# Two-batch adaLN attention and int8 product on eight cores: loads, orders, sharing and banks set anew, and the last tile's stores split over two queues

### Which function is being tuned?

```python
# x (16, 512, 512), conditioning (16, 128), mask (512, 512), 16 heads of D = 32
q, k, v = (proj(Wq), proj(Wk), proj(Wv))            # x @ W.T, split into heads
scores = jnp.einsum('bhsd,bhtd->bhst', q, k) * D ** -0.5
scores = jnp.where(mask[None, None, :, :], -jnp.inf, scores)
out = jnp.einsum('bhst,bhtd->bhsd', jax.nn.softmax(scores, axis=-1), v)
out = out.transpose(0, 2, 1, 3).reshape(B, S, E) @ Wo.T
rms = jnp.sqrt(jnp.mean(out * out, axis=-1, keepdims=True) + EPS)
mod = jax.nn.silu(conditioning) @ Wc.T + bc
shift, sc = jnp.split(mod, 2, axis=-1)
xn = out / rms * rms_scale * (1.0 + sc[:, None, :]) + shift[:, None, :]
lhs_scale, rhs_scale = _absmax_scale(xn, (2,)), _absmax_scale(rhs, (0,))
acc = int8(round(xn / lhs_scale)) @ int8(round(rhs / rhs_scale))
return x + acc * lhs_scale * rhs_scale
```

### Which lines change?

The search tables and the written orders of all five engines are replaced. The first load is x0's chunk 0, and `rhs` is loaded ahead of `wo`. ScalarE's small activation, which stood in the middle, is its first instruction. The low parts of x0 and wq chunk 3 and of wv chunk 0 are on GpSimd, and that of wk chunk 3 on VectorE; all of batch 1's output copies are on ScalarE. The banks are grouped in another way, and TensorE's order has the max scores of batch 0 ahead of the values, and the four `rhs_turn` together after the first scores. In the last tile VectorE adds the first half of the residual before it rescales the second half; ScalarE's queue stores the first half and SyncE's the second. The additions of tiles (0,3), (1,1) and (1,2) are on VectorE and those of (0,2) and (1,0) on GpSimd.

```diff
@@ -15,17 +15,18 @@
 
 
 LO = {
-    "dve": (("wq", 0), ("x0", 0), ("x0", 1), ("wq", 1), ("wq", 2), ("x0", 2), ("x0", 3), ("wq", 3), ("wk", 0),
-        ("wk", 1), ("wk", 2), ("x1", 0), ("x1", 1), ("x1", 2), ("wv", 0),),
-    "pool": (("wk", 3), ("x1", 3), ("wv", 2), ("wv", 1), ("wv", 3), ("wo", 1), ("wo", 2), ("wo", 0), ("wo", 3),),
+    "dve": (("x0", 0), ("wq", 0), ("wq", 1), ("x0", 1), ("wq", 2), ("x0", 2), ("wk", 1), ("wk", 0), ("wk", 2),
+        ("wk", 3), ("x1", 0), ("x1", 1), ("x1", 2),),
+    "pool": (("x0", 3), ("wq", 3), ("x1", 3), ("wv", 2), ("wv", 1), ("wo", 2), ("wo", 0), ("wv", 3), ("wv", 0),
+        ("wo", 1), ("wo", 3),),
 }
 OC = {
-    "act": ((0, 1), (1, 3), (1, 2),),
-    "dve": ((0, 0), (0, 2), (0, 3), (1, 0), (1, 1),),
+    "act": ((0, 0), (0, 2), (1, 0), (1, 1), (1, 2), (1, 3),),
+    "dve": ((0, 1), (0, 3),),
 }
...
 RES = {
-    "dve": ((0, 2), (1, 0), (1, 3),),
-    "pool": ((0, 0), (0, 1), (0, 3), (1, 1), (1, 2),),
+    "dve": ((0, 3), (1, 1), (1, 2), (1, 3),),
+    "pool": ((0, 0), (0, 1), (0, 2), (1, 0),),
 }
 RQZ = {
-    "act": ((0,), (1,), (3,),),
-    "dve": ((2,),),
+    "act": ((0,), (3,),),
+    "dve": ((1,), (2,),),
 }
 RC = {
-    "act": ((3,),),
-    "dve": ((0,), (2,), (1,),),
+    "act": ((2,),),
+    "dve": ((0,), (1,), (3,),),
 }
 BANKS = (
-    (("CNB",), ("Q", 1, 0), ("Q", 1, 1), ("Q", 1, 3), ("SC", 0, 0, 0), ("MX", 1, 2, 1), ("SC", 0, 2, 1),
-        ("PV", 0, 2), ("PV", 0, 3), ("SC", 1, 3, 0), ("PV", 1, 2), ("WO", 1, 0), ("QT", 0, 2),),
-    (("K", 0), ("KT", 0), ("V", 0), ("MT", 0), ("SC", 0, 0, 0), ("RSM",), ("MX", 1, 2, 1), ("SC", 0, 2, 1),
-        ("MT", 1), ("PV", 1, 0), ("SC", 1, 3, 0), ("PV", 1, 3), ("WO", 0, 2), ("WO", 1, 3), ("QT", 1, 2),),
...
-    (("K", 1), ("KT", 1), ("V", 1), ("SC", 0, 0, 1), ("SC", 0, 1, 0), ("PV", 0, 0), ("PV", 0, 1),
-        ("SC", 1, 1, 1), ("DEN", 1), ("WO", 0, 1), ("FF", 0, 1), ("QT", 1, 3),),
-    (("CNT",), ("Q", 1, 2), ("SC", 0, 0, 1), ("SC", 0, 1, 0), ("DEN", 0), ("SC", 1, 1, 1), ("PV", 1, 1),
-        ("WO", 1, 1), ("QT", 1, 0),),
...
+    (("Q", 0, 2), ("MX", 0, 0, 0), ("MX", 0, 1, 1), ("KT", 1), ("V", 0), ("MM",), ("RT", 3), ("MX", 1, 2, 0),
+        ("MX", 1, 3, 1), ("SC", 0, 3, 1), ("SC", 1, 1, 0), ("SC", 1, 2, 0), ("SC", 1, 3, 0), ("PV", 1, 3),
+        ("FF", 0, 0),),
+    (("MX", 0, 0, 1), ("MX", 0, 1, 0), ("MX", 0, 2, 1), ("V", 1), ("MX", 1, 1, 0), ("SC", 0, 0, 1),
+        ("MX", 1, 2, 1), ("SC", 0, 2, 0), ("SC", 0, 3, 0), ("SC", 1, 0, 0), ("SC", 1, 1, 1), ("SC", 1, 3, 1),
+        ("WO", 1, 3), ("QT", 1, 0), ("FF", 1, 2),),
+    (("Q", 0, 1), ("MX", 0, 0, 1), ("MX", 0, 1, 0), ("MX", 0, 2, 1), ("MX", 1, 1, 0), ("SC", 0, 0, 1),
+        ("MX", 1, 2, 1), ("SC", 0, 2, 0), ("SC", 0, 3, 0), ("SC", 1, 0, 0), ("SC", 1, 1, 1), ("SC", 1, 3, 1),
+        ("QT", 0, 3), ("QT", 1, 2),),
+    (("Q", 0, 0), ("Q", 1, 2), ("MX", 0, 3, 0), ("MX", 1, 0, 1), ("MT", 0), ("SC", 0, 0, 0), ("SC", 0, 1, 0),
+        ("PV", 0, 0), ("DEN", 0), ("SC", 1, 2, 1), ("WO", 0, 0), ("WO", 1, 1), ("QT", 0, 2), ("FF", 0, 3),
+        ("QT", 1, 3), ("FL", 0),),
+    (("CNB",), ("K", 0), ("KT", 0), ("Q", 1, 1), ("MX", 0, 3, 0), ("MX", 1, 0, 1), ("SC", 0, 0, 0),
+        ("SC", 0, 1, 0), ("PV", 0, 1), ("MT", 1), ("PV", 0, 2), ("PV", 0, 3), ("SC", 1, 2, 1), ("WO", 1, 0),
+        ("FF", 1, 0), ("FL", 1),),
 )
@@ -365,40 +368,39 @@
                     sp.dma_start(out[b, t * P:(t + 1) * P, :], xr[b][:, t, :]).then_inc(stored, 16)
 
                 def last_store(b, t):
-                    for i in range(2):
-                        half = slice(i * E // 2, (i + 1) * E // 2)
-                        sp.wait_ge(residual.of(b, t), residual.count(b, t) + i)
-                        sp.dma_start(out[b, t * P:(t + 1) * P, half], xr[b][:, t, half]).then_inc(stored, 16)
-
+                    half = slice(E // 2, E)
+                    sp.wait_ge(residual.of(b, t), residual.count(b, t) + 1)
+                    sp.dma_start(out[b, t * P:(t + 1) * P, half], xr[b][:, t, half]).then_inc(stored, 16)
+
+                load("x0", 0)
                 load("wq", 0)
-                load("x0", 0)
-                load("x0", 1)
                 load("wq", 1)
                 load_mask()
+                load("x0", 1)
                 load("wq", 2)
                 load("x0", 2)
+                load("x0", 3)
                 load("wq", 3)
-                load("x0", 3)
+                load("x1", 2)
+                load("wk", 0)
+                load("wk", 1)
+                load("wk", 2)
                 load("x1", 0)
-                load("wk", 0)
-                load("wk", 2)
-                load("wk", 1)
                 load("wk", 3)
                 load("x1", 1)
+                load("x1", 3)
+                load("wv", 1)
+                load("wv", 3)
                 load("wv", 2)
-                load("x1", 2)
-                load("x1", 3)
+                load("wv", 0)
                 load_small()
-                load("wv", 3)
-                load("wv", 1)
-                load("wv", 0)
+                load_rhs()
                 load_wo()
-                load_rhs()
-                store_mod()
                 load_residual(1)
                 load_residual(0)
+                store_mod()
+                load_gains(1)
                 load_gains(0)
-                load_gains(1)
                 store(0, 0)
                 store(0, 1)
                 store(0, 2)
...
                 constants()
+                split_lo("x0", 3)
+                split_lo("wq", 3)
+                split_lo("x1", 3)
                 zeroes()
-                split_lo("wk", 3)
-                split_lo("x1", 3)
                 split_lo("wv", 2)
                 split_lo("wv", 1)
-                split_lo("wv", 3)
-                split_lo("wo", 1)
                 split_lo("wo", 2)
                 split_lo("wo", 0)
+                split_lo("wv", 3)
+                split_lo("wv", 0)
+                split_lo("wo", 1)
                 split_lo("wo", 3)
-                output_low(0, 1, 1)
...
             def scalar(act):
+                def first_half_store(b, t):
+                    half = slice(0, E // 2)
+                    act.wait_ge(residual.of(b, t), residual.count(b, t))
+                    act.dma_start(out[b, t * P:(t + 1) * P, half], xr[b][:, t, half]).then_inc(stored, 16)
+
...
+                first_activation()
+                split_hi("x0", 0)
                 split_hi("wq", 0)
-                split_hi("x0", 0)
+                split_hi("wq", 1)
                 split_hi("x0", 1)
-                split_hi("wq", 1)
                 split_hi("wq", 2)
                 split_hi("x0", 2)
+                split_hi("x0", 3)
                 split_hi("wq", 3)
-                split_hi("x0", 3)
                 split_hi("wk", 0)
-                split_hi("x1", 0)
                 split_hi("wk", 1)
                 split_hi("wk", 2)
                 split_hi("wk", 3)
+                split_hi("x1", 0)
                 split_hi("x1", 1)
+                split_hi("x1", 2)
+                keys_left()
+                split_hi("x1", 3)
+                keys_high(0)
                 query_high(0, 0)
                 query_high(0, 1)
-                split_hi("x1", 2)
                 query_high(0, 2)
...
                 turned_copy(1, 2)
                 turned_copy(1, 3)
+                first_half_store(1, 3)
...
             def vector(dve):
                 def constants():
@@ -899,7 +910,6 @@
                         nc.vector.scalar_tensor_tensor(xm[:, b * ST + t, half], bank_of("FL", i)[:, 0:E // 2],
                                                        row_scale[:, col(b, t)], rhs_scale[:, half],
                                                        ALU.mult, ALU.mult).then_inc(rescaled, 1)
-                    for i, half in enumerate(halves):
                         dve.wait_ge(rescaled, n4(b, t) + i)
                         nc.vector.tensor_tensor(xr[b][:, t, half], xm[:, b * ST + t, half], xr[b][:, t, half],
                                                 ALU.add).then_inc(residual.of(b, t), 1)
...
+                split_lo("x0", 0)
+                split_lo("wq", 0)
+                split_lo("wq", 1)
+                split_lo("x0", 1)
+                left_keys()
+                left_count()
+                flag_products()
+                split_lo("wq", 2)
+                at_least_one()
+                split_lo("x0", 2)
                 selectors()
-                split_lo("wq", 0)
-                split_lo("x0", 0)
-                split_lo("x0", 1)
-                split_lo("wq", 1)
-                split_lo("wq", 2)
                 valid_keys()
-                split_lo("x0", 2)
-                split_lo("x0", 3)
-                split_lo("wq", 3)
+                share()
+                split_lo("wk", 1)
                 split_lo("wk", 0)
-                left_keys()
-                split_lo("wk", 1)
-                left_count()
```

(247 more changed lines are left out.)

40 lines of the change are left out of this document (15 added, 25 removed), and 21 rows, old and new, of the table BANKS.

### What does the profiler show before the change?

One profiled execution on the slowest core, in us unless ns is written; L12 is line 12 of the kernel. 1 busy time (PEld: TensorE's weight loads), 2 busy tenths in 40 slices (PEclk: granted clock), 3 DMA queues, 4 the chain that ended last, 5 costly groups with the idle time before them and its releaser, 6 DMA issues.

```text
span 124.8 us, 3037 instructions; the slowest of 8 cores (121.5 to 124.8 us)
## 1 busy us (share of the span) xinstructions
PE 108.4 (87%) x867; PEld 74.0 (59%) x868; DVE 96.8 (78%) x198; ACT 65.6 (53%) x116; POOL 35.2 (28%) x48
## 2 busy tenths in 40 slices
PE   5979999799999998876989789999999989999500
PEld 5856888477878775454443245548877867654200
DVE  3178669987888999997902698699999999999910
ACT  0758399458005563666087466845363645886100
POOL 6000004507005490000000000052275582277800
PEclk9999999999999999999999999999999999999975
DMA  2999999978400000001989700000000000005741
GB/s 66 184 286 307 263 327 332 270 247 157 179 5 0 0 0 5 0 0 23 225 181 322 269 4 5 0 3 0 5 3 0 3 0 0 0 5 222 261 171 44
DMA packets 7050, 13.66 MB, mean 109 GB/s; under 512 B 746, under 2 KB 1002, under 8 KB 7028
## 3 DMA queue, kind: packets, MB, share of 16 engines
q1 hardware_dynamic: 7028, 13.39, 37.0%
HBM read 11.29 MB, written 2.11 MB: 107 GB/s over the span
## 4 chain that ended last, share of the span: by engine, by line
PE 51%; issue 12%; DVE 9%; DMA 8%; ACT 6%; SPq 6%; DVEq 1%; POOL 1%; ACTq 0%; POOLq 0%
DMA x_raw<-in_xT 8%; PE banks L233 7%; PE banks L1265 7%; PE banks L235 6%; PE banks L234 6%; SPq L325 5%; PE banks L1295 5%; ACT pr L559 4%; PE banks L1252 4%; PE banks L1237 3%; DVE mx L810 3%; PE banks L1213 2%; PE banks L1285 2%; PE banks L1243 2%; PE banks L1241 2%
## 5 line engine op out<-in xcount | busy, mean ns | idle before, releaser
L559 ACT ACTIVATE pr<-banks 128x1024 f32<-128x1024 f32 x16 | 15.5, 1021 | 12.0 <-PE banks L1243 10.9
L810 DVE TENSOR_REDUCE mx<-banks 128x8 f32<-128x1024 f32 x16 | 18.9, 1218 | 3.4 <-PE banks L1213 3.2
L488 POOL TENSOR_TENSOR O_lo<-ou,O_hi 128x256 fp32r<-128x256 f32 x9 | 6.9, 783 | 39.0 <-ACT O_hi L572 39.0
L233 PE MATMUL banks<-wo_hi,O_hi 128*128 128x512 f32 x32 | 13.0, 408 | 0.3 <-DVE O_lo L488 0.3
L235 PE MATMUL banks<-wo_hi,O_lo 128*128 128x512 f32 x32 | 12.7, 397 | 0.0
L234 PE MATMUL banks<-wo_lo,O_hi 128*128 128x512 f32 x32 | 12.7, 396 | 0.0
L1265 PE MATMUL banks<-pr,sums_at 128*32 128x256 f32 x128 | 8.9, 383 | 1.0 <-ACT pr L559 1.0
L543 ACT ACTIVATE q_hi<-banks 128x512 fp32r<-128x512 f32 x8 | 4.7, 596 | 7.6 <-PE banks L235 7.5
L1252 PE MATMUL banks<-pr,v 128*32 128x512 f32 x64 | 8.5, 600 | 0.1
L577 ACT ACTIVATE sq_junk<-banks 128x512 bf16<-128x512 f32 x8 | 4.7, 593 | 6.9 <-PE banks L235 6.9
L817 DVE COPY ou<-banks 128x512 f32<-128x512 f32 x5 | 3.5, 690 | 6.2 <-PE banks L1252 6.2
(11 more groups left out here) (139 smaller groups left out, 271.5 us busy)
## 6 DMA issues: line engine op xcount, KB each, us to landing
x_raw<-in_xT SPq DMA_DIRECT2D x8, 256.0 KB, 7.8
xr<-in_x SPq DMA_DIRECT2D x2, 1024.0 KB, 9.7
out<-xr SPq DMA_DIRECT2D x7, 256.0 KB, 2.1
wq_raw<-in_L_cond_Wq SPq DMA_DIRECT2D x4, 256.0 KB, 6.3
wk_raw<-in_L_cond_Wk SPq DMA_DIRECT2D x4, 256.0 KB, 9.1
wv_raw<-in_L_cond_Wv SPq DMA_DIRECT2D x4, 256.0 KB, 10.2
wo_raw<-in_L_cond_Wo SPq DMA_DIRECT2D x1, 1024.0 KB, 13.3
rhs_raw<-in_L_ffn_rhs SPq DMA_DIRECT2D x1, 1024.0 KB, 7.6
```

Source lines behind the costliest of these rows:

```text
L233: nc.tensor.matmul(out_ap, lhs_hi(k), rhs_hi(k), start=(k == 0), stop=False)
L488: ns.tensor_tensor(O_lo[:, g, tok], ou[b][:, g, tok], O_hi[:, g, tok].bitcast(F32), ALU.subtract).then_inc(o_lo.of(b, i, g), 1)
L559: nc.scalar.activation(pr[:, (n4(b, g) - 1) % 2, heads, :], two_banks("SC", b, g, pair), ACT.Exp, scale=SCALE).then_inc(ex_done, 1)
L810: nc.vector.reduce_max(columns[:, heads, :, c], two_banks("MX", b, c, pair).rearrange("p r (t k) -> p r t k", k=P), AX.X).then_inc(mx_red[ ...
```

### How fast was the old version?

| what | before |
|---|---|
| time, median of 3 runs | 125.72 us (125.41 to 127.34) |
| the profiled execution's own time | 126.39 us |
| its span, slowest core (range of the cores) | 124.8 us (121.5 to 124.8) |
| TensorE busy | 108.4 us (87%) |
| VectorE, ScalarE, GpSimd busy | 96.8, 65.6, 35.2 us |
| the chain that ended last | PE 51%, issue 12%, DVE 9%, DMA 8%, ACT 6%, SyncE's queue 6% |
| one reduction of maxima on VectorE (L810), mean of 16 | 1218 ns |
| one low part of x on VectorE (L483), mean of 7 | 997 ns |
| one rounding of rhs on VectorE (L943), one instruction | 0.47 us |

### What was expected?

TensorE was taken to bound the kernel, its work unchanged. Head 0.9, middle 0.8 and tail 0.6 us sum to 2.3 us, less 0.2 us for new waits: 125.7 becomes 123.6 us, range 121.6 to 125.9.

### What happened to the run time?

Change in run time: +2.1%.

| what | before | after |
|---|---|---|
| time, median | 125.84 us (125.41 to 127.34) | 128.26 us (127.81 to 128.57) |
| ratio of the two | | 1.021, interval 1.014 to 1.027 |
| the profiled execution's own time | 126.39 us | 128.57 us |
| its span, slowest core (range of the cores) | 124.8 us (121.5 to 124.8) | 127.0 us (121.0 to 127.0) |
| TensorE, VectorE, ScalarE, GpSimd busy | 108.4, 96.8, 65.6, 35.2 us | 111.3, 93.9, 67.2, 36.4 us |

The change made the kernel slower, by 2.4 us.

A forecast was written before the change was run, and what follows sets the result against it.

The forecast's parts named there:

- the middle: Smaller gap before 24.53 us and less VectorE work from 38 to 53 us: 0.8 us off together.
- all new waits of the in-order engines: An allowance against the summed gains, for engines newly waiting in their order: 0.2 us lost.
- The head: At the start, the function table loads during the first transfer: about 1.2 us off, 0.9 us of it kept.
- The tail: At the end, addition (1,2) on VectorE and the last half's store not queued behind the first's: about 0.6 us off.
- The rival named for a slower kernel: Regrouped banks make first scores wait on VectorE, 3.3 us; head and tail return 1.5 us: 127.5 us; chance 0.07.

The follow-up runs named there:

- the first four of the six variants that were run: Changed kernel with wv ahead of wo on GpSimd, 125.90 us; wo loaded ahead of rhs, 125.11 us; old tail, 127.57 us; that GpSimd order plus old tail, 124.91 us.
- the last two: Changed kernel again with no edit, 128.55 us; changed kernel with wv ahead of wo on GpSimd and both half stores from SyncE, 124.24 us.

### Why was the prediction wrong, and what the change did?

The prediction was 123.6 us, within 121.6 to 125.9, most likely no change beyond 2% or faster; the kernel took 128.26 us against 125.84.

**The main cause** is an order on GpSimd together with a late load. The change put the low parts of two chunks of `wv` behind those of two chunks of `wo`, and the load of `wo` behind that of `rhs`, which waits for the keys. `wo` was issued at 26.2 instead of 15.7 us and landed at 37.2 us; the `wv` parts, which had nothing to do with it, were ready at 44.1 us. TensorE idled up to 1.9 us, and on five of eight cores its clock was then granted at 1.2 GHz instead of 2.4 for some microseconds (0.50 in the mean from 45 to 50 us on the slowest). With only GpSimd's order mended (`wv` ahead of `wo`), the wait was gone on every core and the kernel took 125.90 us where the kernel before took 127.98 on the same chip (ratio 0.985, 0.974 to 0.996); with only `wo` loaded ahead of `rhs`, 125.11 us (0.978, 0.968 to 0.989). The same mending of GpSimd's order on top of a changed kernel with the old tail took it from 127.57 to 124.91 us (lowest 125.54 and 124.41). With GpSimd's order mended and both half stores from SyncE, the kernel took 124.24 us (lowest 122.97) beside 128.55 (lowest 126.90) for the changed kernel and 125.81 (lowest 125.09) for the one before.

The slowest core of the changed kernel took 30.7 us from the key rows to the first scores, that of this last mended kernel 26.4 us. How the 4.3 us between them divide is only worked out: 1.9 us is the wait, and the other 2.4 us is put down to the low clock, less the waits for VectorE that it hid. The Trainium skill, "TensorE: Matmul & The Clock Gate", section "What's actually happening", has the array's clock held at half by default and released by activity. The rows agree in kind: 0.50 after the idle time and 1.00 before it. They show no fixed edge: with 1.64 us of idle time one core kept its clock, and with 1.57 us another lost it; when the changed kernel was run again, one core lost it with 1.22 us.

**The step that failed: the middle.** It was counted as 0.8 us gained, from what VectorE pays for and from x1's earlier chunk, and 0.2 us was put down for all new waits of the in-order engines. That term is the one that failed. The sum of VectorE's work was read, but not what each engine would now stand behind: from the key rows to the first scores the slowest core took 5.8 us more (1.4 us of that moved in from behind), and against the kernel with the order mended and both half stores from SyncE the loss is 4.3 us on the slowest core and 3.2 us in the median of the cores (28.42 against 25.25 us). The diff had both facts in plain sight: `wo` behind a load with a wait, and `wv` behind `wo`.

The 0.8 us itself may have been there under the loss. Less the 1.4 us of work that moved in, that mended kernel takes 23.9 us in the median of the cores for a stretch that took 24.8 to 24.9 us before, so about 1 us less, though its slowest core, at 25.0 us, shows none of it. The reason given does not account for it: VectorE was busy 14.4 us of the 15 from 38 to 53 us, but it made its last low part of a load by 28.4 us in the kernel before, so the 2 us of such parts that it lost lay ahead of that window.

**A gain that was not forecast** lies behind the first scores. There the change took 3.0 us off (64.9 to 61.9 us from first scores to last product), of which 1.4 us is the work moved ahead. TensorE's waits for the exponentials fell from 3.3 us (2.3 and 1.0) to 0.8 us; that the four `rhs_turn` between the first two score blocks fill them is what the orders suggest, and it was not tried alone.

**The head** was right in its mechanism, and what is left of it is less than it seems. The function table is loaded at 1.44 us, while the first transfer is in flight, and the first product starts 0.8 us sooner in the median of the cores. But the 0.9 us were forecast to last, and by the first product of the key rows the lead is 0.1 us in the median of the cores and 0.5 us in the mean (the slowest core, which started no sooner, is 0.8 us ahead there; the wait for a low part of x at about 24 us shrank from 0.76 to 0.32 us). The DMA engines, which the prediction had busy at 8 to 9 tenths until about 28 us, were at 9 tenths until 25 us and at 7 tenths from there to 28 us.

**The tail** was forecast to give 0.6 us and cost instead. The prediction put one addition (0.67 us) on VectorE ahead of the last tile; there were two, 1.28 us together, and the interleaved halves wait 0.47 us for each other. The last half is added 4.46 us after the last product starts, for 3.14 us before. From that start to the end it is 8.8 us in the median of the cores, for 7.0 us before (8.9 and 8.7 us on the slowest cores). With the whole tail put back besides GpSimd's order, the kernel took 124.91 us for 125.90 us, so it costs about 1 us; that kernel's end still took 8.0 us in the median of the cores, and why it is not 7.0 us is open. The half stores on one queue or on two made no difference (8.2 to 9.3 against 8.6 to 9.2 us from the last product to the end). The Trainium skill, "DMA: Bandwidth & Descriptors", section "Issuing engines are not separate DMA queues", says that a second issuing engine saves issue time only; these stretches agree.

**The rival named for a slower kernel** had the right side and the wrong cause. It had the banks regrouped so that the first scores wait for two maxima and two roundings on VectorE, 3.3 us. TensorE's waits show none of that before the first scores, and mending GpSimd's order or `wo`'s load alone, with the banks as changed, removed the loss.

### What carries over to other kernels?

Where engines run strictly in their written order, check every moved piece for what it now stands behind, down to the transfer that feeds that one and the wait in front of its issue: a piece whose own input is ready can be held by a neighbour's late load. Short idle times on TensorE are to be priced with the clock that may follow, and with the longest of the cores. Ahead of the last tile, count every whole-tile operation on the engine that ends the kernel.

### What did the hardware show?

- The size of the loss differs from core to core: `wo`, issued at 24.9 us on one core and at 26.2 us on another of the same execution, took 8.8 us to land on the first and 11.0 us on the second.
- The last half store of the changed kernel, alone on SyncE's queue, took 3.7 to 4.1 us to land on seven cores and 1.8 us on the eighth, which still ended 4.1 us after its last addition, where the others took 4.2 to 4.7 us. Why is open: the two stores together on one queue had medians of 2.5 to 3.8 us in the kernel before and 2.9 to 3.6 us with GpSimd's order mended and both half stores from SyncE.
- A fall of the clock was no mark of the change alone, and where it fell differed from core to core. In the kernel before two cores were granted 0.57 and 0.72 from 58 to 62 us, and took 65.8 and 66.1 us from the first scores to the last product, where the other six took 64.6 to 64.9 us. With only GpSimd's order mended two cores were granted 0.57 in the same window and took 63.4 us, where the other six took 61.8 to 61.9 us, and these two were the slowest of that execution.
- In the profiles of the first four of the six variants that were run, the granted clock was 0.81 to 0.85 from 20 to 30 us on most cores, with TensorE busy; in the last two, later on the same chip, it was 1.00 on all cores in that stretch. It is neither of the clock's two levels. The Trainium skill, "TensorE: Matmul & The Clock Gate", section "Seeing it yourself", tells of a limiter that takes a whole die to 13/16 of the clock once three of its cores run dense matmuls. 0.81 is that ratio, but the reach differs here: with only GpSimd's order mended, two cores of one die were granted 0.81 in that stretch and the other two 1.00.
